# Softplus remainder of the full fronts on VectorE instead of ScalarE, with new slots, and a rebuilt tail

## The diff under test

The remainder of softplus in fronts 3, 4 and 5 is made by VectorE in one instruction (d), as it is in fronts 0 to 2, and ScalarE's F and G go; the slots of these fronts, and some of fronts 0 to 2, are moved. In the tail: two of the four early projections of the last window move behind the last sum, and the sum before it into step 61; the projection's bias goes into the first pass (`part`) instead of the second, and `part` and x are added for two tiles at a time; the orders of units 2 and 3 are given apart instead of in lockstep; unit 3 starts with the shared expert; the bias b2 joins the shared expert's bank, so that the last addition (s2) goes; half of the normalisation (n) is done by VectorE; and a table load is placed behind the last `ct`.

```diff
-PE_0 = table((0, "x0"), (1, "x1"), (1, "x2"), (2, "c0"), (4, "x3"), (5, "c2"), (8, "xp"), (10, "dt0"), (10, "dt1"),
+PE_0 = table((0, "x0"), (1, "x1"), (2, "c0"), (3, "x2"), (4, "x3"), (5, "c2"), (8, "xp"), (10, "dt0"), (10, "dt1"),
...
-             (20, "xp"), (26, "dt0"), (31, "dt1"), (32, "sm0"), (37, "dt2"), (38, "sm1"), (43, "dt3"), (44, "sm2"),
+             (23, "xp"), (26, "dt0"), (31, "dt1"), (32, "sm0"), (37, "dt2"), (38, "sm1"), (43, "dt3"), (44, "sm2"),
...
-ACT_3 = table((-13, "X0"), (-7, "X1"), (-6, "V0"), (-3, "X2"), (-1, "X3"), (2, "V1"), (7, "V2"), (9, "V3"),
-              (16, "SX"), (22, "XP"), (31, "A0"), (31, "R0"), (32, "E0"), (32, "F0"), (33, "L0"), (33, "G0"),
-              (35, "A1"), (35, "R1"), (36, "E1"), (36, "F1"), (37, "L1"), (37, "G1"), (37, "D0"), (39, "A2"),
-              (40, "E2"), (40, "F2"), (40, "L2"), (40, "G2"), (41, "R2"), (41, "D1"), (43, "A3"), (43, "R3"),
-              (44, "E3"), (44, "F3"), (44, "D2"), (45, "L3"), (45, "G3"), (49, "D3"), (53, "Z0"), (56, "Z1"),
-              (59, "Z2"), (61, "Z3"), (61, "SZ"))
-DVE_3 = table((36, "dx0"), (40, "dx1"), (43, "dx2"), (46, "dx3"))
+ACT_3 = table((-12, "X0"), (-7, "V0"), (-6, "X1"), (-2, "X2"), (0, "X3"), (1, "V1"), (6, "V2"), (8, "V3"),
+              (16, "SX"), (23, "XP"), (31, "A0"), (31, "R0"), (32, "E0"), (33, "L0"), (35, "A1"), (35, "R1"),
+              (36, "E1"), (37, "L1"), (37, "D0"), (39, "A2"), (39, "R2"), (40, "E2"), (40, "L2"), (41, "D1"),
+              (43, "A3"), (43, "R3"), (44, "E3"), (44, "D2"), (45, "L3"), (49, "D3"), (51, "Z0"), (54, "Z1"),
+              (57, "Z2"), (59, "Z3"), (61, "SZ"))
+DVE_3 = table((31, "d0"), (35, "d1"), (36, "dx0"), (39, "d2"), (40, "dx1"), (43, "d3"), (43, "dx2"), (46, "dx3"))
 POOL_3 = table((-12, "hs0"), (-6, "hl2"), (-6, "hs1"), (-4, "hl3"), (-2, "hs2"), (-2, "hs3"), (1, "hl0"), (8, "hl1"))
-PE_FULL = table((-6, "x0"), (1, "c0"), (1, "x1"), (4, "c1"), (6, "x2"), (9, "c2"), (12, "x3"), (15, "c3"),
-                (23, "xp"), (25, "dt0"), (29, "dt1"), (30, "sm0"), (34, "dt2"), (36, "sm1"), (38, "dt3"),
-                (41, "sm2"), (45, "sm3"), (48, "z0"), (51, "z1"), (53, "z2"), (56, "z3"))
-ACT_FULL = table((0, "X0"), (4, "V0"), (6, "X1"), (7, "V1"), (12, "X2"), (16, "V2"), (18, "X3"), (22, "V3"),
-                 (23, "SX"), (29, "XP"), (31, "A0"), (31, "R0"), (32, "E0"), (32, "F0"), (33, "L0"), (33, "G0"),
-                 (35, "A1"), (35, "R1"), (36, "E1"), (36, "F1"), (37, "L1"), (37, "G1"), (37, "D0"), (40, "A2"),
-                 (40, "R2"), (41, "E2"), (41, "F2"), (41, "L2"), (41, "D1"), (42, "G2"), (44, "A3"), (44, "R3"),
-                 (45, "E3"), (45, "F3"), (45, "D2"), (46, "L3"), (46, "G3"), (50, "D3"), (52, "Z0"), (54, "Z1"),
-                 (58, "Z2"), (60, "Z3"), (61, "SZ"))
-DVE_FULL = table((36, "dx0"), (40, "dx1"), (43, "dx2"), (50, "dx3"))
-POOL_FULL = table((2, "hs0"), (3, "hl2"), (6, "hs1"), (7, "hl3"), (10, "hs2"), (15, "hs3"), (18, "hl0"), (22, "hl1"))
+PE_FULL = table((-6, "x0"), (-3, "c0"), (1, "x1"), (4, "c1"), (5, "x2"), (8, "c2"), (11, "x3"), (14, "c3"),
+                (23, "xp"), (25, "dt0"), (29, "dt1"), (30, "sm0"), (33, "dt2"), (36, "sm1"), (37, "dt3"),
+                (40, "sm2"), (44, "sm3"), (46, "z0"), (49, "z1"), (51, "z2"), (54, "z3"))
+ACT_FULL = table((0, "X0"), (4, "V0"), (6, "X1"), (7, "V1"), (11, "X2"), (15, "V2"), (17, "X3"), (21, "V3"),
+                 (22, "SX"), (29, "XP"), (31, "A0"), (31, "R0"), (32, "E0"), (33, "L0"), (35, "A1"), (35, "R1"),
+                 (36, "E1"), (37, "L1"), (37, "D0"), (39, "A2"), (39, "R2"), (40, "E2"), (41, "L2"), (41, "D1"),
+                 (43, "A3"), (43, "R3"), (44, "E3"), (45, "L3"), (45, "D2"), (49, "D3"), (50, "Z0"), (52, "Z1"),
+                 (56, "Z2"), (58, "Z3"), (61, "SZ"))
+DVE_FULL = table((31, "d0"), (35, "d1"), (36, "dx0"), (39, "d2"), (40, "dx1"), (43, "d3"), (43, "dx2"), (46, "dx3"))
+POOL_FULL = table((2, "hs0"), (2, "hl2"), (6, "hs1"), (6, "hl3"), (10, "hs2"), (14, "hs3"), (18, "hl0"), (22, "hl1"))
 POOL_LAST = only(POOL_FULL, lambda name: name not in ("hl0", "hl1"))
...
-PROJ_EARLY = {60: (0,), 61: (1,), 62: (2,), 63: (3,)}
+PROJ_EARLY = {61: (0,), 62: (1,)}
...
-           (46, "m2"), (48, "m3"), (57, "s2"), (57, "b2"), (57, "b3"), (57, "v2"), (57, "v3"), (59, "e2"), (60, "x2"),
-           (60, "y2"), (60, "z2"), (60, "k2")),
+           (46, "m2"), (48, "m3"), (57, "s2"), (63, "b2"), (63, "b3"), (63, "v2"), (63, "v3"), (63, "e2"), (64, "x2"),
+           (64, "y2"), (64, "z2"), (64, "k2")),
...
-TAIL_PE = (("tr",), ("lg",), ("up0",), ("up1",), ("up2",), ("up3",), ("up4",), ("ct",),
-           *[(f"dn{e}",) for e in range(EALL + 1)])
-TAIL_ACT = (("g1", "r1"), ("n0", "n1"), ("xt",), ("ab", "ex", "ln"), ("g3", "r3"), ("h0", "h1"), ("h2", "h3"), ("h4", "h5"), ("h6", "h7"), ("h8",),
-            ("ct",), ("g2", "r2"), ("n2", "n3"))
-TAIL_DVE = (("b0", "b1", "v0", "v1", "e1"), ("x1", "y1", "z1", "k1"), ("lg", "lc", "q1", "q2", "q3", "q4", "q5"), ("t1", "t2", "t3", "t4", "t5"), ("x3", "y3", "z3", "k3", "q6"),
-            *[(f"a{e}",) for e in range(EALL)], ("s2", "b2", "b3", "v2", "v3", "e2"), ("x2", "y2", "z2", "k2"))
+TAIL_PE = ("", "2tr 3tr", "2lg 3lg", "2up0 3up0 2up1 3up1", "2up2 2up3 2up4 3up2 2ct 3up3 3up4",
+           "2dn0 2dn1 3ct 2dn2 2dn3 2dn4 2dn5 2dn6 2dn7 2dn8", "3dn0 3dn1 3dn2 3dn3 3dn4 3dn5 3dn6 3dn7 3dn8")
+TAIL_ACT = ("2g1 2r1 3g1 3r1", "2n0 2n1", "2xt 3xt", "2ab 2ex 2ln 3ab 3ex 3ln", "2g3 2r3 3g3 3r3",
+            "2h0 2h1 3h0 3h1", "2h2 2h3 3h2 3h3", "2h4 2h5 2h6 2h7 2h8 3h4 3h5 2ct 3h6 3h7 3h8 3ct", "2g2 2r2 2n2",
+            "3g2 3r2 3n2")
+TAIL_DVE = ("2b0 2b1 2v0 2v1 2e1 3b0 3b1", "2x1 3v0 2y1 3v1 2z1 3e1 2k1", "3x1 3y1 3z1 3k1 3n0 3n1",
+            "2lg 2lc 2q1 2q2 2t1 2q3 2t2 2q4 2t3 2q5 2t4 2t5 3lg 3lc 3q1 3q2 3t1 3q3 3t2 3q4 3t3 3q5 3t4 3t5",
+            "2x3 2y3 2z3 2k3 2q6 3x3 3y3 3z3 3k3 3q6",
+            "2a0 2a1 2a2 2a3 2a4 2a5 2a6 2a7 2a8", "2b2 2b3 2v2 2v3 2e2 3a0 2x2 2y2 2z2 2k2 2n3",
+            "3a1 3a2 3a3 3a4 3a5 3a6 3a7 3a8 3b2 3b3 3v2 3v3 3e2 3x2 3y2 3z2 3k2 3n3")
+
+
+def unit_and_name(names):
+    return [(int(each[0]), each[1:]) for each in names.split()]
+
+
+def of_unit(phases, k):
+    own = [name for names in phases for at, name in unit_and_name(names) if at == k]
+    return {name: n + 1 for n, name in enumerate(own)}
 
 
...
+        def expert_at(x, n):
+
+            return (NEXP + n) % EALL if x is late[-1] else n
...
             for x in units:
-                sp.wait_ge(x.m_act, x.act["n3"])
+                if x.tail:
+                    sp.wait_ge(x.m_act, x.act["n2"])
+                    sp.wait_ge(x.m_dve, x.dve["n3"])
+                else:
+                    sp.wait_ge(x.m_act, x.act["n3"])
                 sp.dma_start(a["out"][x.k * UNIT:(x.k + 1) * UNIT, :].rearrange("(t p) m -> p t m", t=2),
...
-                elif name[0] == "F":
-
-                    i = int(name[1])
-                    act.wait_ge(s_act, FRONT.act_at(f, f"E{i}"))
-                    if i:
-                        act.wait_ge(s_pe, FRONT.pe_at(f, f"sm{i - 1}"))
-                    op = nc.scalar.activation(soft_d(f, i), soft_e(f, i), ACT.Identity, bias=1.0)
-                elif name[0] == "G":
-
-                    i = int(name[1])
-                    act.wait_ge(s_act, FRONT.act_at(f, f"F{i}"))
-                    op = nc.scalar.activation(soft_d(f, i), soft_d(f, i), ACT.Identity, bias=minus_one[:, 0:1])
...
-                for x in late:
-                    for name in names:
-                        expert(x, name)
+                for k, name in unit_and_name(names):
+                    expert(units[k], name)
+                if "3ct" in names:
+                    nc.scalar.preload_act_table_set(EXP_AND_LOG)
...
-                        dve.wait_ge(x.m_dve, x.dve["s2"])
+                        dve.wait_ge(x.m_dve, x.dve[f"a{EALL - 1}" if x.tail else "s2"])
...
+                elif kind == "n":
+
+                    t = int(k)
+                    dve.wait_ge(x.m_dve, x.dve[f"k{t // 2 + 1}"])
+                    src = x.s_a if t < 2 else x.x1
+                    op = nc.vector.tensor_scalar(x.x1[:, t % 2, :], src[:, t % 2, :], x.rstd[:, t // 2, t % 2:t % 2 + 1],
+                                                 x.shift[:, t // 2, t % 2:t % 2 + 1], ALU.mult, ALU.add)
...
                 elif kind == "a":
 
-                    e = int(k)
-                    dve.wait_ge(x.m_pe, x.pe[f"dn{e}"])
-                    dve.wait_ge(x.m_dve, x.dve[f"a{e - 1}" if e else "q6"])
-                    for t in range(2):
-                        op = nc.vector.scalar_tensor_tensor(x.x1[:, t, :], x.dn[e % len(x.dn)][:, t * DM:(t + 1) * DM],
-                                                            x.comb[:, t, e:e + 1], x.x1[:, t, :], ALU.mult, ALU.add)
+                    n = int(k)
+                    e = expert_at(x, n)
+                    dve.wait_ge(x.m_pe, x.pe[f"dn{n}"])
```

(102 more changed lines are left out.)

## The program it belongs to

```python
def mamba_block(x, in_W, conv_w, conv_b, xproj_W, dt_W, dt_b, A_log, Dp, out_W):
    xi, z = jnp.split(x @ in_W.T, 2, axis=-1)              # D_INNER = 512 each
    xc = silu(causal_conv4(xi, conv_w) + conv_b)
    x_dbl = xc @ xproj_W.T                                 # rank 16, B 16, C 16
    dt = softplus(x_dbl[..., :16] @ dt_W.T + dt_b)
    Bm, Cm = x_dbl[..., 16:32], x_dbl[..., 32:]
    # h = exp(dt * A) * h + dt * x * B ; y = sum_n h * C, over time
    y = selective_scan(xc, dt, Bm, Cm, -jnp.exp(A_log), Dp)
    return (y * silu(z)) @ out_W.T
x = layernorm(x + concat(mamba(x), flip(mamba(flip(x)))) @ proj_W.T + proj_b)
# experts: 8, the two best of sqrt(softplus(logits)) weigh them, and one shared
shared = silu(X @ sW1 + sb1) @ sW2 + sb2
routed = sum_e combine[e] * (silu(X @ rW1[e] + rb1[e]) @ rW2[e] + rb2[e])
x = layernorm(x + shared + routed)
```

## The kernel as it stood

| what | value |
|---|---|
| time, median of 3 runs | 728.26 us (727.61 to 741.45) |
| profiled execution, its own time | 729.47 us |
| span of its slowest core (core 3) | 727.7 us |
| spans of the eight cores | 721.9 to 727.7 us |
| granted TensorE clock, mean of a core | 0.856 to 0.872 |
| VectorE busy in stretches of 40 us, 280 to 480 us | 37.24, 37.44, 38.23, 39.03, 36.74 us |
| busy, whole span: TensorE, VectorE, ScalarE, GpSimd | 577.9, 594.2, 489.5, 528.9 us |

### Profiler output for the unedited kernel

One profiled execution on the slowest core, in us unless ns is written; L12 is line 12 of the kernel. 1 busy time (PEld: TensorE's weight loads), 2 busy tenths in 40 slices (PEclk: granted clock), 3 DMA queues, 4 the chain that ended last, 5 costly groups with the idle time before them and its releaser, 6 DMA issues.

```text
span 727.7 us, 6680 instructions; the slowest of 8 cores (721.9 to 727.7 us)
## 1 busy us (share of the span) xinstructions
PE 577.9 (79%) x1774; PEld 256.8 (35%) x1774; DVE 594.2 (82%) x876; ACT 489.5 (67%) x870; POOL 528.9 (73%) x260
## 2 busy tenths in 40 slices
PE   8897889789765778589697789697557777899994
PEld 3233234324320222134122234122124553456783
DVE  2486796669898987999899999889999967693646
ACT  2656986889768776865987866986855658240633
POOL 0137766767869986999898999888999989680000
PEclk9979799989986589899788899888759797589897
DMA  5186443066710714536244233334343020000000
GB/s 138 47 275 231 172 155 113 29 206 213 244 63 4 287 60 159 186 147 217 94 175 160 74 143 117 87 148 159 102 144 117 0 116 0 1 0 15 15 1 29
DMA packets 28171, 84.46 MB, mean 116 GB/s; under 512 B 3851, under 2 KB 5397, under 8 KB 22758
## 3 DMA queue, kind: packets, MB, share of 16 engines
q1 hardware_dynamic: 28134, 84.04, 33.4%
HBM read 57.41 MB, written 9.83 MB: 92 GB/s over the span
## 4 chain that ended last, share of the span: by engine, by line
PE 51%; DVE 15%; ACT 14%; POOL 9%; issue 9%; DMA 1%; DVEq 0%; ACTq 0%; SPq 0%; POOLq 0%
DVE h L1392 8%; PE mb L1533 7%; PE mb L1502 6%; PE fb L1544 6%; POOL p L1002 5%; POOL u L988 4%; DVE u L1366 4%; PE y L1679 3%; ACT da L908 3%; PE fb L1533 3%; PE y L1502 3%; PE mb L1570 2%; PE fb L1657 2%; PE fb L1521 2%; PE fb L1619 1%
## 5 line engine op out<-in xcount | busy, mean ns | idle before, releaser
L1392 DVE TENSOR_TENSOR_SCAN h<-da,state,u 128x512 f32<-128x512 f32 x256 | 311.0, 1264 | 15.3 <-ACT da L908 11.4
L1002 POOL TENSOR_TENSOR p<-h,c_rows 128x2048 f32<-128x2048 f32 (+1 forms) x78 | 287.1, 3688 | 31.3 <-DVE h L1392 25.5
L908 ACT ACTIVATE da<-dt_s,a_neg 128x512 f32<-128x512 f32 x384 | 254.8, 685 | 69.3 <-DVE h L1392 63.2
L988 POOL TENSOR_TENSOR u<-dtx_s,b_rows 128x512 f32<-128x512 f32 (+2 forms) x95 | 231.6, 2440 | 35.1 <-DVE h L1380 32.1
L1380 DVE SCALAR_TENSOR_TENSOR h<-da,u 128x512 f32<-128x512 f32 x128 | 82.7, 684 | 19.7 <-ACT da L908 18.2
L1679 PE MATMUL y<-p,fold 128*32 128x512 f32 x504 | 76.7, 687 | 27.5 <-POOL p L1002 27.4
L1366 DVE TENSOR_TENSOR u<-b_ps,dtx_s 128x1024 f32<-128x1024 f32 x64 | 89.6, 1400 | 6.0 <-issue 3.2
L1544 PE MATMUL fb<-x_t,fw 128*128 128x512 f32 x128 | 68.4, 661 | 20.6 <-DMA fw<-in_fw 6.9
L1533 PE MATMUL mb<-xi,fw 128*128 128x512 f32 x112 | 54.4, 631 | 6.1 <-ACT xc L790 5.2
L1544 PEld LDWEIGHTS fb<-x_t,fw 128*128 128x128 f32 x128 | 24.7, 206 | 61.2 <-issue 40.8
L1502 PE MATMUL mb<-zs,ident 128*128 128x512 f32 x48 | 33.1, 778 | 16.2 <-ACT zs L737 12.1
(11 more groups left out here) (314 smaller groups left out, 846.3 us busy)
## 6 DMA issues: line engine op xcount, KB each, us to landing
dt_s<-dt_d SPq DMA_DIRECT2D x16, 1024.0 KB, 7.0
dtx_s<-dtx_d SPq DMA_DIRECT2D x16, 1024.0 KB, 9.6
dt_s<-p SPq DMA_DIRECT2D x32, 256.5 KB, 2.8
dtx_s<-dt_and_rows SPq DMA_DIRECT2D x32, 256.0 KB, 2.7
b_rows<-bc SPq DMA_DIRECT2D x5, 1024.0 KB, 7.0
dt_d<-dt_and_rows SPq DMA_DIRECT2D x16, 256.0 KB, 2.6
dtx_d<-dt_and_rows SPq DMA_DIRECT2D x16, 256.0 KB, 2.2
c_rows<-bc SPq DMA_DIRECT2D x16, 256.0 KB, 5.9
```

The lines of the kernel that those rows point to most:

```text
L908: nc.scalar.activation(da[s % DA][:, :], src, ACT.Exp, scale=a_neg[:, w.dir, s:s + 1]).then_inc(s_exp, 1)
L988: nc.gpsimd.tensor_tensor(u[:, at + own:at + 4, :], dtx_s[:, i % 2, own:4, :], b_rows[:, w.buf, q:q + 1, :].broadcast_to([P, 4 - own, T]), ...
L1002: op = nc.gpsimd.tensor_tensor(p[:, to:to + count, :], h[:, at:at + count, :], c_rows[:, q:q + 1, :].broadcast_to([P, count, T]), ALU.mult)
L1392: nc.vector.tensor_tensor_scan(h[:, s % RING, :], da_s, u_s, state[:, w.dir, s:s + 1], ALU.mult, ALU.add).then_inc(s_scan, 1)
```

## Measured

The edit hardly moved the run time (-0.45%).

The change makes the kernel 0.45% faster: the ratio of its runs to those of the kernel before is 0.9955, with an interval of 0.9934 to 0.9975. On 728.3 us that is 725.0 us (3.3 us less, between 1.8 and 4.8), just above the forecast range. In the profiled run of the changed kernel these are cores 0 to 3, 6 and 7, at 719.1 to 719.7 us, and what is shown of it is core 2.

What follows compares the result with a forecast made beforehand. VectorE was taken to bound the fronts beside full scans and in-order TensorE the tail, with VectorE becoming the bound behind the first addition; 728.3 - 3.5 - 6.5 = 718 us, range 711 to 724.

Steps and rivals of the forecast that it cites:

- 3.5 us from the fronts: Three fronts beside full scans: about 9.5 us of VectorE waits back, less 6 us for added work; 3 to 4 us gained.
- 6.5 us from the tail: After the last scans: 4 to 5 us reach the first addition, fewer table loads and halved scaling help; together 6 to 7 us.
- its two products gone from the tail: TensorE around the last scans: the projection's bias gone from there, 1.12 us twice, helping the gate come sooner.
- 14.6 us of waits: VectorE beside full scans: 9.5 us waiting for D before dx, 5.1 for a decay; about 9.5 us expected back.
- The forecast's price: VectorE beside the scans: the moved operation takes 0.58 us in the median, 0.42 undisturbed; twelve add 5.0 to 7.0 us.
- The strongest way to the other side: VectorE waits at d for in-order ScalarE's E, middle loses 7 us, reordered tail instructions block: 730 us; no separate chance given.
- the last gate would come 5 us sooner: Head of the tail, TensorE: two projections moved, bias gone, x and part added in pairs; gate about 5 us sooner.
- the end would lose its table loads: End of the tail: three table loads of 1.28 us go, of which about 2.5 us delayed the last n2.

## Review

### Why the forecast was too good

The forecast was 718 us, 1.4% faster, as 3.5 us from the fronts and 6.5 us from the tail. Measured were 0.45%, 3.3 us in the timed runs, and 4.8 us on a typical core of the traces: the tail (from the last scan to the end) 5.7 us shorter, the warm part 1.8 shorter, and the full windows between them 2.8 longer. The 5.2 us missing on that core are nearly made up by 3.3 for a bias product that moved, 3.1 for the fronts and 0.8 for the tail, less 2.2 that a normalisation gave back by leaving the full windows.

**The main cause of the miss: the bias of the projection, moved out of the tail into the middle, was counted as a gain only.** The forecast had its two products gone from the tail (1.12 us each) and put their new place at nothing. They went, one for each 128 tokens, as eight products to windows 3 and 4 (512 tokens in 64 steps each), into steps 7 to 17, where TensorE has no hole (15.97 of 16 us busy, at full clock). The product of y with the gate z, which VectorE makes for each tile, waits there for a sum that TensorE, in order, makes behind these products: on core 2 it waited 1.5 us in each window, where before it waited for nothing. From the gate of step 5 to that of step 21 the two windows took 25.0 and 25.0 us before and 28.2 and 28.6 us after. With the bias alone put back they took 26.4 and 25.9 us, with the new tail and bias but all the old front slots 28.8 and 27.8, and with the new fronts but no change to tail and bias 25.7 and 25.4. Net of what window 5 takes back, the bias costs 3.3 us before the last scan (462.8 against 459.5 us), which is over half of what the tail won. In the other direction, and not forecast either, the normalisation of unit 0 moved behind the last scan makes the end of window 5 shorter: 15.1 us instead of 17.3 from the gate of step 53 to the last scan.

**The fronts' 3.5 us were mis-sized.** It was said that VectorE bounds the full windows, that making softplus's second term d on VectorE costs 5 to 7 us there, and that two thirds of its 14.6 us of waits come back. The cost was higher: in the changed kernel d was busy 8.9 us (twelve at 0.745, core 2; 8.0 with the fronts alone, core 0) and waited 1.9. The forecast's price, 0.58 us in the median, came from instructions at 84 to 174 us, beside warm steps. The return was on one wait only: that for the emptied dt (D) fell by 7.3 us, from 10.2 to 2.9; that for a decay did not fall (5.1 to 6.6 in the changed kernel, 5.9 with the fronts alone). The new slots and d together made the full windows 1.0 us longer (461.1 against 460.1, with single cores at 459.3 to 460.3 before and 460.3 to 463.2 after) and the warm part, of which nothing was forecast, 1.4 us shorter. So the fronts gave 0.4 us, not 3.5. The kernel with the fronts alone was all the same 3.3 us faster in the timed runs; that this is near the forecast is luck, as most of it (2.7 us) lies in the tail, whose code had not changed and where the stretches at 1.2 GHz fell otherwise. The strongest way to the other side, that VectorE waits at d for E and wins nothing in the middle, was half right: the middle won nothing, but d waited twice, 1.9 us in all, and for TensorE's sum of the tile before, not for E.

**The tail was right in mechanism and nearly in size.** It was said that TensorE, in order, bounds the head of the tail, that the last gate would come 5 us sooner and that the end would lose its table loads, for 6 to 7 us together. Measured: the tail fell from 69.5 to 63.8 us, 5.7 less. The gate came 7.2 us sooner (5.2 us behind the last scan instead of 12.4), the first addition of an expert's output 5.0. Some of the 7.2 goes with the clock: on most cores of the changed kernel TensorE's long stretch at 1.2 GHz in window 5 ends 21.2 us ahead of the last scan, on most cores before 16.9. On core 3, where it ends 17.5 ahead, the gate came 6.7 us behind the last scan, 5.7 sooner than before. Behind the first addition only 0.7 us were won, where 2 were expected. The loads did go: from the last addition to the end it is 6.6 us instead of 9.4. But the additions of unit 3 follow each other at 0.98 us where those of two alternating units followed at 0.86, while TensorE delivered at 0.86 in both; as I read it, which was not tried, each now waits for the one right before it on the same rows. A normalisation also stands before them now.

**Putting the bias back is still not a better kernel by more than the interval.** The changed kernel with the bias in its old place gave 0.9942, against 0.9955: the middle won its 3.3 us, but four of six undisturbed tails took 69.8 us instead of 64.2, by a stretch at 1.2 GHz at the head of the tail of 6.8 us instead of 3.4, and a second one in a row of nine-row products with the expert bias b2. With these split between the units, or left out, the second was gone on every core compared, and the tails of those with the long first one were 66.7 and 66.0 us. Of the undisturbed cores of the changed kernel one has its fall in this row and none at the head of its tail, and the others run the row at full clock; what decides it was not tried.

### What to carry to other kernels

A piece of work taken off the end of a kernel is put somewhere else: look up the stretch where it lands, and if its engine has no hole there, price it at its full length times its count, and look up which wait of the bounding engine ends behind it. To move work onto the bounding engine pays only for waits that it removes on that engine; count the instruction as it runs beside its neighbours, not alone. Split a program's time by a mark that all versions have (here the gate) before believing a total that is within the scatter.

### What the runs showed of the hardware

d on VectorE (L1139) is 0.40 to 0.43 us where no product of GpSimd is running as it starts, but 0.70 to 0.75 and 1.42 to 1.43 us where GpSimd is multiplying u (core 2). Here it issues 1.2 us into that product of 2.34 us, ends 0.3 us behind it, and the next GpSimd product starts before d's end is recorded:

```profile
473.14 1.42 DVE L1139 TENSOR_SCALAR zs<-zs 128x512 f32<-128x512 f32 x1
474.48 2.45 DVE L1408 TENSOR_TENSOR_SCAN h<-da,state,u 128x512 f32<-128x512 f32 x2
...
471.93 2.34 POOL L994 TENSOR_TENSOR u<-dtx_s,b_rows 128x1024 f32<-128x1024 f32 x1
474.23 4.70 POOL L1008 TENSOR_TENSOR p<-h,c_rows 128x2048 f32<-128x2048 f32 x1
```

This agrees with the Trainium skill, "SBUF — State Buffer", section "SBUF: two separate sides": VectorE's instructions of some forms and GpSimd's take a shared pair of ports as an exclusive lock, and the loser blocks for the whole instruction. It adds that only forms with a two-port mode, or with two inputs in SBUF, do so; no run here separates these.

TensorE's clock fell from 2.4 to 1.2 GHz with TensorE counted busy all the time (6.00 of 6 us in the stretches with 0.93 and 0.50 above), in a row of full products alternating with nine-row ones, and the same row on another core left it alone. The Trainium skill, "TensorE: Matmul & The Clock Gate", section "What's actually happening", gives these two levels, set by how busy the engine has been; the levels agree with the rows of the undisturbed cores, and the busy share of the profile was no guide to the fall.
